# The last sequence's x2 is made by VectorE, and the order of steps is searched anew

### What does this kernel compute?

```python
x = x + _layernorm(_L0_attn_ref(_layernorm(x), ...))   # the scan: h = a_t * h + bx_t; y_t = sum_n c_t * h
x = x + _layernorm(_L0_ffn_ref(_layernorm(x), ...))    # the experts

def _L0_ffn_ref(x, gate_w, gate_b, w1, b1, w2, b2):
    gate_logits = jnp.einsum('bsd,de->bse', x, gate_w) + gate_b
    gate_weights = jax.nn.softmax(gate_logits, axis=-1)
    topk_values, topk_indices = jax.lax.top_k(gate_weights, TOP_K)
    hidden = jax.nn.relu(jnp.einsum('bsd,edh->bseh', x, w1) + b1)
    expert_out = jnp.einsum('bseh,ehd->bsed', hidden, w2) + b2
    sel = jnp.take_along_axis(expert_out, topk_indices[..., None], axis=2)
    return jnp.sum(topk_values[..., None] * sel, axis=2)
```

### Which lines change?

For the last sequence alone, ScalarE ends after the scale (`rs_1`), and VectorE makes the shift `nb_1` for all four columns at once and then x2, in a new step `x2_last`. TensorE's `gate_turn` of that sequence waits for it. For the other seven sequences nothing is changed in the instructions. All values of `URGENCY` are new, and with them the order of the steps on all engines. Some of them, by group (0 to 3): `tile_turn` (39.35, 13.0, 91.6, -23.25) becomes (533.3, 105.35, 52.6, 56.0); `tile_down` (327.75, 227.2, -63.9, 55.2) becomes (415.7, -28.9, 23.3, 74.0); `decay` (-17.2, -56.95, 88.7, 444.85) becomes (100.3, -64.75, -16.95, 67.25).

```diff
@@ ON and cost_of @@
-    "DVE": "norm_first dt_first stats shift_all gx drive scan y_stats x1 gate_bias softmax second starts slots y_shift mix mix_shift add tile_sum tile_ids id_shift",
+    "DVE": "norm_first dt_first stats shift_all gx drive scan y_stats x1 x2_last gate_bias softmax second starts slots y_shift mix mix_shift add tile_sum tile_ids id_shift",
...
 def cost_of(kind, i):
+    if kind == "x1_scale" and i == SEQS - 1:
+        return 0.6
     return COST_EARLY[kind] if i < LATE and kind in COST_EARLY else COST[kind]
@@ tasks @@
-        at("x2", b, 0, ("x1_scale", b, 0), *(("scatter", b - NX2, r) for r in range(TOPK * K)))
-        at("gate_turn", b, 0, ("x2", b, 0))
+        at("x2" if b < SEQS - 1 else "x2_last", b, 0, ("x1_scale", b, 0), *(("scatter", b - NX2, r) for r in range(TOPK * K)))
+        at("gate_turn", b, 0, ("x2" if b < SEQS - 1 else "x2_last", b, 0))
@@ ScalarE, x1_scale @@
                 nc.scalar.activation(rs_1[:], lv_1[:], ACT.Exp, scale=-0.5).then_inc(s["x1_scale"], 1)
+                if b == SEQS - 1:
+                    return
                 act.wait_ge(s["x1_scale"], b + 1)
                 for k in range(K):
                     last = nc.scalar.activation(nb_1[:, k:k + 1], nm_1[:, k:k + 1], ACT.Identity, scale=rs_1[:, k:k + 1])
@@ VectorE @@
+            def x2_last(b, _):
+
+                dve.wait_ge(s["x1_scale"], b + 1)
+                x2_sent(dve, b - NX2)
+                nc.vector.scalar_tensor_tensor(out=nb_1[:], in0=mv_1[:, :, 0], scalar=-1.0, in1=rs_1[:], op0=ALU.mult,
+                                               op1=ALU.mult).then_inc(s["nb_last"], 1)
+                dve.wait_ge(s["nb_last"], 1)
+                for k in range(K):
+                    last = nc.vector.tensor_scalar(x2[:, b % NX2, k, 0:D], x1[:, K * b + k], rs_1[:, k:k + 1], nb_1[:, k:k + 1],
+                                                   ALU.mult, ALU.add)
+                last.then_inc(s["x2_last"], 1)
@@ TensorE, gate_turn @@
-                pe.wait_ge(s["x2_ready"], b + 1)
+                if b == SEQS - 1:
+                    pe.wait_ge(s["x2_last"], 1)
+                else:
+                    pe.wait_ge(s["x2_ready"], b + 1)
```

More of the change, by code:

```diff
@@ L101 @@
     "count": 0.5, "tile_turn": 0.46, "tile_pick": 0.05, "tile_up": 0.94, "tile_down": 0.94,
-    "dt_add": 1.3, "norm_first": 0.9, "delta_first": 0.5, "dt_first": 0.65, "weigh": 2.4, "scatter": 1.27, "gather": 1.27, "add": 0.7,
+    "dt_add": 1.3, "norm_first": 0.9, "x2_last": 1.45, "delta_first": 0.5, "dt_first": 0.65, "weigh": 2.4, "scatter": 1.27, "gather": 1.27, "add": 0.7,
     "weights_2": 0.4, "clear": 0.4, "rows_out": 0.4, "b_spread": 0.4, "tile_weights": 0.7, "tile_load": 0.4, "tile_store": 0.4,
@@ L111 @@
 HOP = 0.18
-URGENCY = {'add': (20.45, 1.2, -89.75, -70.2), 'b_spread': (33.75, -92.8, 34.85, -44.65), 'channels': (23.2, 17.4, -37.9, -64.4), 'clear': 14.1, 'count': (-68.05, -79.5, -60.95, -89.45), 'decay': (-17.2, -56.95, 88.7, 444.85), 'delta': (52.2, 48.5, -65.05, 78.2), 'delta_first': 69.45, 'drive': (-6.15, -8.6, 108.8, 66.35), 'dt_add': (24.8, 24.45, -52.15, 49.8), 'dt_first': -47.2, 'gate_bias': (22.15, 44.95, -77.15, -6.5), 'gate_copy': (41.55, 103.5, 7.2, 74.5), 'gate_exp': (-20.65, -1.85, -69.1, 30.0), 'gate_logits': (22.9, -60.05, -41.9, 43.25), 'gate_turn': (-45.5, -24.45, -59.5, -55.75), 'gather': (68.05, 74.3, 6.35, 96.9), 'gx': (7.45, 14.45, 18.4, -43.45), 'id_set': (-48.25, -35.35, -57.9, 57.95), 'id_shift': (-49.15, 74.2, -52.75, -122.55), 'mix': (-76.1, 0.3, -6.0, 56.35), 'mix_scale': (14.55, -49.4, -62.85, 27.7), 'mix_shift': (-37.55, 24.35, -36.45, -98.4), 'norm': (0.15, -12.35, -16.65, 70.65), 'norm_first': -71.8, 'norm_u': (-18.3, -35.35, 15.65, -66.8), 'reduce': (-53.45, -62.65, 35.35, 19.5), 'result': (-30.55, -51.45, -5.7, 27.4), 'rows': (-62.65, -57.9, 31.85, -44.8), 'rows_out': (-64.35, 62.1, 3.7, 67.75), 'scales_all': 64.2, 'scan': (-15.5, 58.3, -7.6, -12.3), 'scatter': (16.45, 30.8, -84.5, -65.65), 'second': (-19.65, -21.85, -41.15, -88.5), 'shift_all': -50.6, 'skip_copy': (62.6, 37.65, 1.8, -63.6), 'slots': (-63.9, -42.95, -43.5, -12.35), 'softmax': (-68.05, 25.6, 46.45, -19.75), 'softplus': (-21.85, 27.05, 31.8, -45.65), 'spread': (24.3, -19.3, 37.1, 66.3), 'starts': (-56.35, -43.9, -98.4, 0.55), 'states': (-66.95, -62.35, 39.2, -74.3), 'stats': (-22.45, -32.65, 7.25, -70.25), 'store': (-45.25, -51.05, 36.45, 54.35), 'tile_copy': (-98.35, 60.5, -87.4, -99.9), 'tile_down': (327.75, 227.2, -63.9, 55.2), 'tile_ids': (13.05, -84.55, -36.6, 91.85), 'tile_keep': (15.55, -71.1, 38.7, 25.65), 'tile_load': (54.4, -35.65, -31.9, -50.3), 'tile_pick': (-32.35, -51.25, 4.45, -3.5), 'tile_relu': (81.75, -42.4, -25.55, -89.05), 'tile_send': (20.15, -8.65, -80.85, -33.8), 'tile_store': (110.5, -12.35, 51.45, -16.4), 'tile_sum': (-89.05, -60.7, -45.75, -77.4), 'tile_turn': (39.35, 13.0, 91.6, -23.25), 'tile_up': (-31.15, -22.45, -6.7, -15.5), 'tile_weights': (21.1, -2.3, -78.05, 2.8), 'turn': (84.75, -76.0, -36.45, -64.7), 'turn_u': (-50.25, 51.35, -80.85, 24.35), 'weigh': (41.15, 11.85, -2.45, 7.85), 'weights_2': 14.1, 'x1': (-26.8, 33.45, -65.2, -49.9), 'x1_scale': (-0.4, -72.25, 41.65, 18.95), 'x2': (-26.45, -86.9, 73.75, -11.9), 'y_scale': (-60.55, -40.35, 3.6, -65.45), 'y_shift': 38.75, 'y_stats': (-71.1, 48.05, 101.0, -87.4), 'yg_load': (39.55, -60.7, 68.85, 12.1)}
@@ new lines @@
+URGENCY = {'x2_last': 74.05, 'add': (68.75, 78.4, 50.65, -71.35), 'b_spread': (7.9, -59.45, -62.5, -26.4), 'channels': (-25.85, 34.45, -70.8, -26.75), 'clear': -65.8, 'count': (-5.45, -76.5, 39.85, -81.15), 'decay': (100.3, -64.75, -16.95, 67.25), 'delta': (-17.95, -50.8, -35.5, 64.3), 'delta_first': 76.15, 'drive': (67.2, 39.1, 99.8, 69.65), 'dt_add': (56.35, 10.95, -52.2, -11.5), 'dt_first': 0.1, 'gate_bias': (91.5, 60.25, -68.45, -31.75), 'gate_copy': (-68.05, -27.25, 43.2, 78.45), 'gate_exp': (17.45, 3.2, -35.85, 6.7), 'gate_logits': (35.2, 24.95, 43.35, -43.1), 'gate_turn': (-81.15, 9.45, -16.9, 0.2), 'gather': (-38.65, 70.95, 27.8, 39.0), 'gx': (48.95, 62.35, 15.3, 61.55), 'id_set': (-37.15, 17.45, -17.3, 21.1), 'id_shift': (21.65, 41.5, -34.25, -15.65), 'mix': (34.2, -2.7, -36.15, 1.7), 'mix_scale': (-28.9, 2.05, -72.4, -6.95), 'mix_shift': (10.6, 16.85, -12.65, 64.15), 'norm': (-0.9, -20.5, 34.5, -45.5), 'norm_first': -62.95, 'norm_u': (-72.15, -50.1, 44.0, 49.2), 'reduce': (-91.05, -8.4, 34.0, 36.3), 'result': (19.7, 58.8, 78.3, -30.9), 'rows': (24.5, -71.6, 109.2, -59.75), 'rows_out': (-28.65, -38.4, 54.55, 69.5), 'scales_all': -53.6, 'scan': (71.3, 63.55, 17.2, -3.85), 'scatter': (-60.85, 8.35, -53.15, -65.1), 'second': (-21.3, -69.55, 27.05, 0.4), 'shift_all': 58.55, 'skip_copy': (-62.45, -46.35, 69.35, 6.2), 'slots': (-58.6, 21.15, 39.75, -29.15), 'softmax': (-59.85, -91.3, 24.7, 6.45), 'softplus': (9.3, 22.05, -8.8, -9.6), 'spread': (29.05, 49.25, -50.4, 21.1), 'starts': (-68.05, 58.25, -33.05, -23.3), 'states': (73.2, -39.55, 27.1, -15.2), 'stats': (30.3, -39.0, 48.7, 1.45), 'store': (-24.6, -64.15, -37.95, -56.75), 'tile_copy': (60.4, 35.05, 24.3, 61.2), 'tile_down': (415.7, -28.9, 23.3, 74.0), 'tile_ids': (5.5, 35.55, -29.05, -24.95), 'tile_keep': (57.25, 3.2, 15.6, 58.95), 'tile_load': (35.9, 6.3, -51.4, -56.7), 'tile_pick': (59.5, 12.8, 43.55, -37.6), 'tile_relu': (28.45, -3.85, 18.6, 75.85), 'tile_send': (6.7, 44.3, -15.05, 38.55), 'tile_store': (-26.75, -3.65, 44.2, 7.7), 'tile_sum': (96.55, 52.9, 45.0, 40.25), 'tile_turn': (533.3, 105.35, 52.6, 56.0), 'tile_up': (-73.15, -60.3, 13.6, -33.55), 'tile_weights': (75.75, -24.6, -54.45, 16.2), 'turn': (37.85, -61.55, -70.05, 2.75), 'turn_u': (-12.2, -8.8, 6.65, 69.35), 'weigh': (-63.4, -6.6, 40.7, 85.5), 'weights_2': -50.05, 'x1': (-42.7, 20.0, 13.4, 43.75), 'x1_scale': (6.85, 21.1, 20.9, -62.55), 'x2': (-74.55, 47.85, -15.5, -41.15), 'y_scale': (40.65, 25.65, -26.15, -70.6), 'y_shift': 66.35, 'y_stats': (-40.75, -20.0, -40.3, 6.3), 'yg_load': (7.4, 23.2, 60.3, 58.55)}
@@ L560, in program @@
             dt_ready gx_ready decayed driven scanned weighed reduced y_stats y_mom y_log y_scale
-            x1_ready x1_stats x1_mom x1_log x1_scale x1_shift x2_ready x2_turned x2_copied logits_ps logits_ready
+            x1_ready x1_stats x1_mom x1_log x1_scale x1_shift x2_ready nb_last x2_last x2_turned x2_copied logits_ps logits_ready
             route_max route_exp top_chain hot_ready second_chain prefix_ready start_chain prefix_used
@@ L1306, in _ @@
             walk(dict(stats=stats, shift_all=lambda _, __: shift_x(1, SEQS, 2),
-                      gx=gx, drive=drive, scan=scan, y_stats=y_stats, x1=x1_sum, gate_bias=gate_bias_, y_shift=y_shift,
+                      gx=gx, drive=drive, scan=scan, y_stats=y_stats, x1=x1_sum, x2_last=x2_last, gate_bias=gate_bias_, y_shift=y_shift,
                       softmax=softmax, second=second, starts=starts, slots=slots, mix=mix_sum,
```

### What does the profiler show before the change?

The page is one execution under the profiler, slowest core; times in us unless marked ns, Lnnn a source line. Parts: engine busy times, 40 slices in busy tenths (PEclk is TensorE's granted clock), DMA queues, the critical chain, the costliest instruction groups (busy, mean ns, idle before and its releaser), DMA issues.

```text
span 445.0 us, 10015 instructions
## 1 busy us (share of the span) xinstructions
PE 384.8 (86%) x2787; PEld 308.1 (69%) x2787; DVE 333.6 (75%) x840; ACT 315.8 (71%) x864; POOL 309.2 (69%) x229
## 2 busy tenths in 40 slices
PE   7169999999889998999997999999999885998900
PEld 2036556556446658989987888999998885998800
DVE  5999999999999998989855799995327543342254
ACT  3768486695269578998799799886875773866513
POOL 4779647565689986648983469998777766777720
PEclk9669999999989999999999899999999996999965
DMA  7799999999687869999997599975887687867241
GB/s 196 251 420 323 394 402 363 319 325 337 207 296 269 323 225 321 410 365 320 377 392 227 166 353 392 406 252 161 244 238 203 193 253 207 251 197 212 81 141 48
DMA packets 66724, 123.08 MB, mean 277 GB/s; under 512 B 7808, under 2 KB 38784, under 8 KB 62320
## 3 DMA queue, kind: packets, MB, share of 16 engines
q1 hardware_dynamic: 61632, 113.55, 75.3%
q0 software_dynamic: 4320, 8.89, 6.3%
q10 hardware_dynamic: 720, 0.01, 0.1%
HBM read 106.50 MB, written 15.92 MB: 275 GB/s over the span
## 4 chain that ended last, share of the span: by engine, by line
PE 40%; DVE 15%; DMA 8%; ACT 6%; issue 6%; POOL 4%; SPq 1%; DVEq 0%; POOLq 0%; ACTq 0%
PE out_ps L1458 10%; PE hid_ps L1437 9%; DVE hs L1089 7%; PE y_ps L1367 6%; DMA slots_in<-x,pos 4%; PE u_ps L1437 3%; PE y_ps L1458 3%; ACT hid_t L998 3%; DVE u_ps L1078 3%; PE misc L1407 2%; POOL ch L783 2%; DMA xt<-slots_in 2%; PE gx_ps L1437 2%; POOL slots_in L803 1%; ACT mix L1017 1%
## 5 line engine op out<-in xcount | busy, mean ns | idle before, releaser
L783 POOL TENSOR_TENSOR ch<-hs,c_rep 128x1024 f32<-128x1024 f32 x64 | 151.1, 2363 | 53.2 <-DVE hs L1089 35.8
L1089 DVE TENSOR_TENSOR_SCAN hs<-ab,u_ps 128x512 f32<-128x512 f32 x128 | 149.3, 1200 | 8.1 <-ACT ab L936 8.1
L936 ACT ACTIVATE ab<-dt,decay 128x512 f32<-128x512 f32 x128 | 89.0, 724 | 35.1 <-DVE hs L1089 34.9
L803 POOL DMA_INDIRECT slots_in<-x,pos x64 | 65.2, 1018 | 28.2 <-issue 13.1
L1078 DVE TENSOR_TENSOR u_ps<-b_rep,gx_ps 128x512 f32<-128x512 f32 x128 | 81.8, 677 | 1.7 <-DMA b_rep<-rows_dram 1.5
L1413 PE MATMUL y_ps<-none 128*128 128x512 bf16 x323 | 78.2, 379 | 0.0
L1458 PE MATMUL out_ps<-w_f,hid_t 128*128 x544 | 74.7, 280 | 1.4 <-ACT hid_t L998 1.4
L998 ACT ACTIVATE hid_t<-hid_ps,w_tile 128x128 f32<-128x128 f32 x224 | 64.0, 373 | 14.0 <-PE hid_ps L1437 12.5
L1367 PE MATMUL y_ps<-ident,ch 128*128 128x128 f32 x512 | 67.5, 275 | 3.9 <-POOL ch L783 3.6
L1458 PEld LDWEIGHTS out_ps<-w_f,hid_t 128*128 128x128 f32 x544 | 66.2, 192 | 2.6 <-issue 1.9
L1367 PEld LDWEIGHTS y_ps<-ident,ch 128*128 128x128 f32 x512 | 58.5, 142 | 13.2 <-POOL ch L783 9.6
(11 more groups left out here) (147 smaller groups left out, 488.1 us busy)
## 6 DMA issues: line engine op xcount, KB each, us to landing
b_rep<-rows_dram SPq DMA_DIRECT2D x64, 512.0 KB, 7.0
c_rep<-rows_dram SPq DMA_DIRECT2D x32, 1024.0 KB, 8.5
w_tile<-w_rows SPq DMA_DIRECT2D x92, 258.0 KB, 4.3
xt<-slots_in SPq DMA_DIRECT2D x20, 258.0 KB
slots_out<-ot SPq DMA_DIRECT2D x33, 128.0 KB
slots_in<-w_f SPq DMA_DIRECT2D x2, 1483.5 KB, 14.0
x<-x SPq DMA_DIRECT2D x8, 256.0 KB, 5.8
out<-mix SPq DMA_DIRECT2D x8, 256.0 KB, 3.3
```

The costliest lines, as they stand in the source:

```text
L783: nc.gpsimd.tensor_tensor(ch[:, n % NCH], hs[:, n % NH], c_rep[:, r // 2, 2 * (r % 2):2 * (r % 2) + 2].rearrange("p n t -> p (n t)"), ALU. ...
L803: nc.gpsimd.indirect_dma_start(out=slots_in[g % SETS], out_offset=bass.IndirectOffsetOnAxis(pos[:, r // K, K * b + r % K:K * b + r % K + 1 ...
L936: nc.scalar.activation(ab[:, i % NA], dt[:, b % 2], ACT.Exp, scale=decay[:, 2 * r + h:2 * r + h + 1]).then_inc(s["decayed"], 1)
L1089: nc.vector.tensor_tensor_scan(hs[:, n % NH, h * T:(h + 1) * T], ab[:, i % NA], u_ps[i % NU][:], 0.0, ALU.mult, ALU.add).then_inc(s["scann ...
```

### What were the times without the change?

| | before |
|---|---|
| median of 3 runs | 449.09 us (447.09 to 452.59) |
| profiled execution, its time | 446.81 us |
| profiled execution, its span | 445.0 us |
| TensorE matmul busy | 384.8 us (86%) |
| VectorE busy | 333.6 us (75%) |
| ScalarE busy | 315.8 us (71%) |
| GpSimd busy | 309.2 us (69%) |
| granted TensorE clock, mean | 0.947 of full speed |

### Faster or slower?

New time over old: 0.9868, so faster.

| | before | after |
|---|---|---|
| median beside each other | 448.09 us (4 runs) | 441.99 us (440.36 to 443.08, 4 runs) |
| ratio to before, 95% interval | 1 | 0.9868 (0.9828 to 0.9908) |
| profiled execution, its time | 446.81 us | 443.08 us |
| profiled execution, its span | 445.0 us | 441.4 us |
| VectorE busy | 333.6 us | 337.4 us |

The change takes 1.3% off. Measured a second time it gave 0.986 (0.9817 to 0.9903).

The account below looks back on a forecast made before the run. VectorE's scans bound the kernel to about 312 us, then TensorE's expert tiles, the last group's waiting on the last sequence. An x2 2.3 us earlier gives 449.1 - 2.3 = 446.8; part lost to queues, 447.5 us, range 441 to 455.

Parts of the forecast that it names:

- a term that the prediction had at nothing: New order of steps on all engines: said to move every other step, larger than the change itself; no gain counted.
- the strongest way to a slower kernel: TensorE behind the scans: new table leaves five more tiles, 1.8 us each, costing 9 us: 458 us; slower by over 2% 0.11.
- the bound of the first 312 us: VectorE's scans bound the kernel up to about 312 us; after them TensorE works through the expert tiles.
- The x2 term: Last sequence's x2, made on VectorE, ready at about 319.8 instead of 322.10 us: worth up to 2.3 us, part lost.
- gate, slots and scatters: Chain from the last sequence's x2 to the last group's tiles; an earlier x2 gains if the steps between move up.
- the 2.5 us that ScalarE no longer spends while it feeds the tiles: ScalarE loses 2.5 us of work just where it also feeds the tiles; no separate gain given.
- TensorE's idle time between 338 and 372 us: TensorE busy only 26.07 of 34 us, its gap ending with a scattered tile's 4.54 us load; lets earlier x2 count.

### Why was the prediction right in range and direction, and where it missed?

**The outcome.** 441.99 us lies in the range of 441 to 455, 1 us from its lower edge; the forecast of 447.5 us had a gain of 1.6 us, and 6.1 us came. Most of the gain came from a term that the prediction had at nothing, so that the time fell into the range by the range's width, and in part by luck.

**The main cause.** The new order of steps keeps VectorE in its scans. From 223 to 265 us VectorE was busy for 29.7 us before and for 39.4 us after, the last scan ends 10.6 us earlier, and TensorE ends its last tile 11.1 us earlier. With x2 put back on ScalarE and only the order new, the kernel still took 0.9894 (0.9863 to 0.9925) of before, and holding VectorE for 13.2 us ahead of the last sequence's scans, in the changed kernel, cost 13.3 us. So the scans have no slack, and most of the gain is the order's.

**The step that failed.** The prediction took the gain from x2 alone and gave the new order no gain at all: it was named only as the strongest way to a slower kernel, with five more tiles left behind the scans. That term was set at zero, and it measured 4.7 us (1.06% of 448). The profile before showed where it could come from: 8.1 us of VectorE's scans waiting for ScalarE's decays (0.4 us after), and 4.5 us in one wait for TensorE's sum over the sixth sequence's states (0.2 us after), in a stage where VectorE is the engine that sets the pace. The prediction called the scans the bound of the first 312 us and did not look at how much VectorE waited (its last scan in fact ends at 306.2 us; up to 312 it waits for the last sum).

**The slower way.** The strongest case for a slower kernel was five more tiles of TensorE's work behind the scans, 9 us. Four came. Busy time of ScalarE in the steps that make a tile's hidden values, four of them to a tile, from the end of the last scan on, before and then after (window, length, ScalarE busy):

```profile
306.20:445.00 138.80, 56.48 (x200) 0.90 0.67 190
```

```profile
295.60:441.00 145.40, 61.45 (x216) 0.91 0.69 192
```

That is 50 tiles before and 54 after. What the prediction had wrong is what they cost. The scans ended 10.6 us earlier, so that by one and the same time both kernels had done as many tiles:

```profile
0.00:315.00 315.00, 51.45 (x181) 0.97 0.89 313
```

```profile
0.00:315.00 315.00, 52.05 (x182) 0.97 0.91 314
```

The tiles left over fall into time in which the scans still ran before. That they are a part of the reason why 10.6 us won by the scans became 6.1 us at the end is likely, but no run shows it. A value of 533 in place of 39 for `tile_turn` of the first group, from which the prediction took its five tiles, says little by itself, since a value only orders steps that are ready at the same moment.

**The x2 term.** The 2.3 us of an earlier x2 were sized well: in the traces x2 follows the scale after 1.36 us in place of 3.71, 2.35 us sooner. That they come through in part was expected for the wrong place. The prediction saw them pass along gate, slots and scatters. With x2 put back on ScalarE in the new order TensorE stood still for 1.96 us behind a late relu, and the third group's tiles were stored and gathered 2.5 us later: so far as the trace shows, what the move is worth passes through the 2.5 us that ScalarE no longer spends while it feeds the tiles, which the prediction named but did not price. The span was 2.1 us longer, in one execution against one. By the times the move is worth 0.3% in the new order, and 0.2% (0.9944 to 1.0019) in the old one; neither is clear of zero.

**What the prediction left out behind the scans.** It took TensorE's idle time between 338 and 372 us (26.07 us busy of 34) as the way by which an earlier x2 reaches the end, and put it down to the load of a scattered tile. The load was 4.2 us of it; 3.8 us were waits for ScalarE's relus. Both went (31.41 us busy after), and the last tile ended 11.1 us earlier (410.7 against 421.8), yet the end moved by 3.6 us in the traces. Behind the tiles stands GpSimd, which the sum did not have. It issues 87 row transfers between its last product by C and the end in both kernels, one in about 1.3 us, and the last 39 of them can only start when the third group's tiles are stored. In the new kernel GpSimd waits 5.96 us for that, and from there to the end it is 68.9 us; with x2 back on ScalarE it is 68.5 us, and with VectorE held for 13.2 us it is 69.0 us, while the start of this stretch moved by 2.5 and 10.9 us. Without 8 of the 39 the changed kernel took 0.9739 of before in place of 0.9868. So, as far as these traces show, the end of the new kernel is the time at which the third group's tiles are stored, and 39 row transfers and the last results behind it.

**What stays open.** Which of the new order's many moves keeps VectorE in its scans. Putting four decays and three scans forward in the old order removed a wait of 3.72 us and brought one of 5.49 us two scans later, with the time unchanged (0.9985, 0.9944 to 1.0025). Putting two scans ahead of the sixth sequence's statistics, which is where the wait of 4.5 us went, was not tried by itself. And how much of the 1.3% belongs to x2: the runs leave room for anything between nothing and about 2.5 us.

### What carries over to other kernels?

When a change comes with a new order of all steps, forecast the order as a term of its own: add up what the bounding engine waits for in the stage that it bounds, and take that as what an order may win, not only as what it may lose. Then ask which serial resource runs from that stage to the end, here the last 39 of GpSimd's row transfers, and what it waits for before it can start, since the two decide how much of a gap closed on another engine is seen. A stall is not mended by putting the step that was waited for forward, as long as the next step in line waits for what was pushed back.

### What did the runs show of the hardware?

A product on VectorE took 2.37 us in the kernel after and 0.70 us in the kernel before, on the same shapes. The timelines of GpSimd and VectorE after, and of VectorE before:

```profile
222.56 2.37 POOL L785 TENSOR_TENSOR ch<-hs,c_rep 128x1024 f32<-128x1024 f32 x1
```

```profile
223.12 2.37 DVE L1071 TENSOR_TENSOR gx_ps<-dt,xa 128x512 f32<-128x512 f32 x1
```

```profile
229.65 0.70 DVE L1067 TENSOR_TENSOR gx_ps<-dt,xa 128x512 f32<-128x512 f32 x1
```

VectorE's product after began while GpSimd's product ran and ended at 225.49 us, 0.56 us after GpSimd's had ended at 224.93. Before, no product of GpSimd ran beside it (229.65 us). The Trainium skill, page "SBUF — State Buffer", section "SBUF: two separate sides", has a GpSimd operation that reads SBUF and a VectorE operation with two SBUF inputs share one pair of ports: whichever starts first keeps it for its whole instruction, and the other waits. VectorE's product here has two such inputs, and GpSimd's reads both of its inputs from SBUF; the trace agrees. The 1.7 us fall in the very stretch in which the new order is faster by ten.
